# A GRU and ternary FFN kernel: the preceding rows placed first, a shifted read of the transposed state at each pass's first step, and GpSimd's Newton steps split in halves over steps 41 to 49

**Profiler page.** One profiled execution on the slowest core, in us unless ns is written; L12 is line 12 of the kernel. 1 busy time (PEld: TensorE's weight loads), 2 busy tenths in 40 slices (PEclk: granted clock), 3 DMA queues, 4 the chain that ended last, 5 costly groups with the idle time before them and its releaser, 6 DMA issues.

```text
span 236.9 us, 8068 instructions; the slowest of 8 cores (234.2 to 236.9 us)
## 1 busy us (share of the span) xinstructions
PE 176.8 (75%) x3238; PEld 114.6 (48%) x3238; DVE 169.4 (71%) x481; ACT 146.7 (62%) x379; POOL 112.2 (47%) x237
## 2 busy tenths in 40 slices
PE   7979989948497777778877767874634838985990
PEld 2434334425386665567666656663423623442450
DVE  1016788888888988887888898776548875679940
ACT  2001687878668887885767798746565565858610
POOL 2012553455656535555655555447777334474100
PEclk9999999997889999999999999999596555899797
DMA  4999999910001665500044454000000000000011
GB/s 88 267 336 315 293 299 234 321 67 3 3 0 60 163 175 157 165 10 4 3 181 160 157 144 170 4 5 17 15 13 11 17 13 9 0 0 4 0 44 54
DMA packets 9223, 23.59 MB, mean 100 GB/s; under 512 B 1100, under 2 KB 3028, under 8 KB 9052
## 3 DMA queue, kind: packets, MB, share of 16 engines
q1 hardware_dynamic: 9120, 23.00, 32.2%
q10 hardware_dynamic: 60, 0.03, 0.0%
HBM read 21.98 MB, written 0.52 MB: 95 GB/s over the span
## 4 chain that ended last, share of the span: by engine, by line
DVE 27%; PE 22%; POOL 20%; issue 15%; ACT 9%; DMA 4%; SPq 1%; POOLq 1%; DVEq 0%; ACTq 0%
PE banks L725 6%; DVE change_flat L1119 6%; POOL room_a L474 5%; POOL share_old L464 5%; POOL states L484 4%; PE banks L688 4%; DMA stage<-w_ih 4%; PE banks L746 4%; DVE whh_lo L1168 3%; PE banks L642 3%; DVE change_hi L1123 2%; DVE banks L1094 2%; DVE share_new L1102 2%; ACT banks L907 2%; DVE gates L1076 2%
## 5 line engine op out<-in xcount | busy, mean ns | idle before, releaser
L688 PE MATMUL banks<-whh_hi,change_hi 128*32 128x256 f16 x640 | 26.5, 289 | 37.3 <-DVE change_hi L1123 37.3
L484 POOL TENSOR_TENSOR states<-share_new,share_old 128x128 f32<-128x128 f32 x50 | 23.0, 461 | 38.8 <-DVE change_flat L1119 36.3
L688 PEld LDWEIGHTS banks<-whh_hi,change_hi 128*32 128x32 f16 x640 | 13.9, 99 | 46.4 <-DVE change_hi L1123 44.5
L1010 ACT ACTIVATE raw<-raw,at 128x512 f32<-128x512 f32 x48 | 31.8, 712 | 0.0
L897 ACT ACTIVATE reset<-banks 128x128 f32<-128x128 f32 x47 | 13.0, 276 | 30.2 <-PE banks L688 30.1
L464 POOL TENSOR_TENSOR share_old<-update,states 128x128 f32<-128x128 f32 x45 | 20.7, 460 | 23.0 <-ACT update L899 22.6
L642 PE MATMUL banks<-stage 128*32 128x384 f32 x320 | 27.7, 487 | 1.4 <-DMA stage<-w_ih 1.4
L671 PE MATMUL banks<-gates,identf 128*128 128x256 f32 x60 | 23.4, 476 | 0.0
L1181 DVE TENSOR_SCALAR stage<-raw 128x512 bf16<-128x512 f32 x48 | 23.1, 482 | 0.0
L1003 ACT ACTIVATE scr<-raw 128x512 f32<-128x512 f32 x35 | 21.6, 622 | 0.1
L902 ACT ACTIVATE keep_new<-update,sc 128x128 f32<-128x128 f32 x50 | 20.1, 403 | 1.8
(11 more groups left out here) (173 smaller groups left out, 391.2 us busy)
## 6 DMA issues: line engine op xcount, KB each, us to landing
raw<-w SPq DMA_DIRECT2D x24, 512.0 KB, 4.6
stage<-w_ih SPq DMA_DIRECT2D x4, 768.0 KB, 12.5
stage<-w_hh SPq DMA_DIRECT2D x3, 768.0 KB, 17.0
gains<-g SPq DMA_DIRECT2D x1, 1024.0 KB, 21.2
stage<-w_hh SPq DMA_DIRECT2D x2, 384.0 KB, 19.5
stage<-x_t SPq DMA_DIRECT2D x1, 640.0 KB, 7.0
gains<-g SPq DMA_DIRECT2D x2, 256.0 KB, 20.1
stage<-x_res SPq DMA_DIRECT2D x1, 512.0 KB, 7.4
```

Source lines behind the costliest of these rows:

```text
L484: pool.tensor_tensor(states[:, place(t), :], share_new[:, t % 2, :], share_old[:, :], ALU.add)\
L688: last = pe.matmul(all_sums(t)[tile(j), HN:UPDATE, :], state[:, tile(k)], w[:, k, j, 0:2 * P], start=False, stop=False, skip_group_check=True)
L1010: act.activation(raw[:, piece(m)], raw[:, piece(m)], ACT.Tanh, scale=at[:, 1, i:i + 1])\
```

**Starting point.**

- time, median of 3 runs: 239.13 us (238.53 to 239.43)
- profiled execution, its own time: 239.02 us
- span of its slowest core (core 3): 236.9 us (cores 234.2 to 236.9)
- PE / DVE / ACT / POOL busy on core 3: 75% / 71% / 62% / 47%
- mean granted clock of TensorE on core 3: 0.907
- chain that ended last: DVE 27%, PE 22%, POOL 20%, issue 15%, ACT 9%

**Task.**

```python
def cell(h, x):
    gi = x @ W_ih + b_ih
    gh = h @ W_hh + b_hh
    r = sigmoid(i_r + h_r)
    z = sigmoid(i_z + h_z)
    n = tanh(i_n + r * h_n)
    return (1 - z) * n + z * h

def linear_bit(x, w, g):
    xq = act_quant(rmsnorm(x, g))                       # scale 127 / max|x|
    s = mean(abs(w))
    wq = round(tanh(w / (s + EPS))) * arctanh(s)        # ternary weights
    return einsum('bsd,od->bso', xq, wq)

h = silu(linear_bit(s, w1, g1)) * linear_bit(s, w2, g2)
out = x + linear_bit(h, w3, g3)                         # s: the GRU's states
```

**Modification.** The tokens that precede a core's own now fill rows 0 to 5, and its own rows 6 to 31, so that the neighbour is always the row below in number. The transposed state gets two columns in front, and the products of a pass's first step read it one column behind (`input_of`). That state is now formed as in any other step, from `share_new` and `share_old` (or `old_less`). So that the column read at the edge of a tile is zero, the last step of a pass closes the last row of each tile: its update gate gets a bias of -1e30 and its `keep_new` becomes 0. A given start state is added by GpSimd at step 9 (`with_given`) and taken from the base again (`base_less_given`). `shift` and `new_start` stay; they feed `starts` alone. The seven halves of GpSimd's Newton steps are at t = 41, 42, 43, 44, 47, 48, 49, the eighth behind the loop; its `pow` is replaced by a DVE `reciprocal` between halves. `inv_rms` of block 0 moves from step 45 to 46.

```diff
-        change_hi = sb("change_hi", [P, RING, P], F16)
+        change_ring = sb("change_hi", [P, RING, 2 + P], F16)
+        change_hi, change_behind = change_ring[:, :, 2:], change_ring[:, :, 1:1 + P]
...
+        def input_of(t):
+            return (change_behind if t and place(t) == 0 else change_hi)[:, t % RING, :]
...
+        def hands_on(t, mode):
+            return mode != "full" and place(t) == STEPS - 1 and t + 1 < MAIN
...
+        ROOT_AT = (LOG, LOG + 1, LOG + 2, LOG + 3, LOG + 6, LOG + 7, LOG + 8)
+        ROOT_TANH_AT = (LOG + 2, LOG + 4, LOG + 8)
...
-            def less_base(t, first, s, kept=0):
+            def less_base(t, s, kept=0):
-                if not first:
-                    pool.wait_ge(old_done, t + 1)
+                pool.wait_ge(old_done, t + 1)
                 at_least(pool, base_kept, kept)
-                if first:
-                    pool.tensor_tensor(old_less[:, :], h_own, base[:, s, :], ALU.subtract).then_inc(less_done, 1)
-                else:
...
+            def with_given(t):
+                pool.wait_ge(old_done, t + 1)
+                pool.tensor_tensor(old_less[:, :], share_old[:, :], h_ahead, ALU.add).then_inc(less_done, 1)
+            def base_less_given():
+                pool.wait_ge(base_kept, 1)
+                pool.tensor_tensor(base[:, 0, :], base[:, 0, :], h_ahead, ALU.subtract).then_inc(base_kept, 1)
...
+            def next_root(n, part):
+                if part == 0:
+                    pool.wait_ge(root_tanh, n)
+                    chain(pool.tensor_tensor(at[:, 5, :], at[:, 4, :], at[:, 4, :], ALU.mult))
+                    chain(pool.tensor_scalar(at[:, 6, :], at[:, 5, :], -1.0, 1.0, ALU.mult, ALU.add))
+                    chain(pool.tensor_tensor(at[:, 8, :], at[:, 0, :], at[:, 4, :], ALU.subtract))
+                else:
+                    pool.wait_ge(inverse_done, n + 1)
+                    chain(pool.tensor_tensor(at[:, 9, :], at[:, 8, :], at[:, 7, :], ALU.mult))
+                    pool.wait_ge(root_done, n)
+                    pool.tensor_tensor(at[:, 11 if n == NEWTON else 3, :], at[:, 3, :], at[:, 9, :], ALU.add)\
+                        .then_inc(root_done, 1)
...
-                if t == LOG:
-                    first_root()
-                if LOG < t <= LOG + NEWTON:
-                    next_root(t - LOG)
+                if t in ROOT_AT:
+                    root(ROOT_AT.index(t))
                 if t == GAINS:
                     token_gains(ffn, 0)
+                if t == GAINS + 1:
+                    inv_rms(ffn, 0, 0, 0, 1)
+            root(2 * NEWTON + 1)
...
-                first = t > 0 and s == 0
-                if first:
-                    dve.wait_ge(shift_ps, (t + SKIPPED) // STEPS)
-                else:
-                    dve.wait_ge(new_done, t)
+                dve.wait_ge(new_done, t)
...
-                dve.tensor_tensor(flat, shift_bank[:, 0:P] if first else share_new[:, (t - 1) % 2, :],
-                                  old_less[:, :] if differs(mode) else h_own if first else share_old[:, :], ALU.add)\
+                dve.tensor_tensor(flat, share_new[:, (t - 1) % 2, :],
+                                  old_less[:, :] if differs(mode) or t == BASE else share_old[:, :], ALU.add)\
                     .then_inc(flat_done, 1)
...
+            def root_inverse(n):
+                dve.wait_ge(root_chain, ROOT_LINKS[n])
+                dve.reciprocal(at[:, 7, :], at[:, 6, :]).then_inc(inverse_done, 1)
```

More of the change, by code:

```diff
@@ L21 @@
 OWN = 26
+LEAD = CHUNKS - OWN
+SHUT = -1e30
 TOKENS_OWN = 256
@@ L148, in gru_ffn_program @@
         starts = sb("starts", [P, 2, P], F32)
-        h_given = sb("h_given", [P, 3, P], F32)
-        h_first, h_own, h_head = (h_given[:, i, :] for i in range(3))
+        h_given = sb("h_given", [P, 4, P], F32)
+        h_first, h_own, h_head, h_ahead = (h_given[:, i, :] for i in range(4))
         row_start = sb("row_start", [P, P], F32)
@@ L157, in gru_ffn_program @@
         by_h = sb("by_h", [P, P], BF16)
-        carry_h = sb("carry_h", [P, P], F32)
+        carry_h = sb("carry_h", [P, P + 2], F32)
+        handed_on, shut = carry_h[:, P:P + 1], carry_h[:, P + 1:P + 2]
         kconst = sb("kconst", [P, 8], F32)
@@ L165, in gru_ffn_program @@
         W_SCALE, H_SCALE, C, INV_C, INV_H, NEG_H = (sc[:, i:i + 1] for i in range(6))
-        H_MAX = sc[:, 7:8]
+        HANDED, H_MAX = sc[:, 6:7], sc[:, 7:8]
         raw = sb("raw", [P, RAW], F32)
@@ L262, in gru_ffn_program @@
         abs_dve = sem("abs_dve")
-        by_h_done, rough_done, rough_gates_done, hi_by_act, carry_in = (
-            sem(n) for n in ("by_h_done", "rough_done", "rough_gates_done", "hi_by_act", "carry_in"))
+        by_h_done, rough_done, inverse_done, rough_gates_done, hi_by_act, carry_in = (
+            sem(n) for n in ("by_h_done", "rough_done", "inverse_done", "rough_gates_done", "hi_by_act", "carry_in"))
         ffn, ffn_again = FfnSemaphores(sem, ""), FfnSemaphores(sem, "_again")
@@ L303, in rough_change, with kept_by @@
             return change_hi[:, t % RING, :].bitcast(BF16)
+        def input_of(t):
+            return (change_behind if t and place(t) == 0 else change_hi)[:, t % RING, :]
+        def kept_by(t):
+            return main_count.stored(t) + (t >= BASE)
+        def hands_on(t, mode):
+            return mode != "full" and place(t) == STEPS - 1 and t + 1 < MAIN
         def quarter(i):
@@ L336, in gru_ffn_program @@
         NEWTON = 3
+        ROOT_AT = (LOG, LOG + 1, LOG + 2, LOG + 3, LOG + 6, LOG + 7, LOG + 8)
+        ROOT_LINKS = (3, 7, 11, 15)
+        ROOT_TANH_AT = (LOG + 2, LOG + 4, LOG + 8)
         def pieces(starts_at, t):
@@ L372, in rows_of @@
         def rows_of(s, j, column, row, n, part):
-            return (htok[j][column:column + n, quarter(part)],
-                    states[part * CHUNKS + row:part * CHUNKS + row + n, s, :])
+            first = part * CHUNKS + LEAD + row
+            return htok[j][column:column + n, quarter(part)], states[first:first + n, s, :]
         ROW_LOADS = [KC * sum(j == block_of for here in SPANS for block_of, _, _, _ in here) for j in range(NBLK)]
@@ L430, in _ @@
             pool.memset(ones[:, :], 1.0)
+            pool.memset(change_ring[:, :, 0:2], 0.0)
             for i, value in enumerate((1.0 / D, 1.0 / H, EPS, -0.5, 0.0, ROUND, 1.0, -1.0)):
@@ L464, in share_of_old @@
                 pool.tensor_tensor(share_old[:, :], update, before, ALU.mult).then_inc(old_done, 1)
-            def less_base(t, first, s, kept=0):
-                if not first:
-                    pool.wait_ge(old_done, t + 1)
+            def less_base(t, s, kept=0):
+                pool.wait_ge(old_done, t + 1)
                 at_least(pool, base_kept, kept)
-                if first:
-                    pool.tensor_tensor(old_less[:, :], h_own, base[:, s, :], ALU.subtract).then_inc(less_done, 1)
-                else:
-                    pool.tensor_tensor(old_less[:, :], share_old[:, :], base[:, s, :], ALU.subtract)\
-                        .then_inc(less_done, 1)
+                pool.tensor_tensor(old_less[:, :], share_old[:, :], base[:, s, :], ALU.subtract).then_inc(less_done, 1)
+            def with_given(t):
[4 more added lines that the diff above has]
+                pool.tensor_tensor(base[:, 0, :], base[:, 0, :], h_ahead, ALU.subtract).then_inc(base_kept, 1)
             def whole_state(t, behind):
@@ L503, in chain @@
                 pool.wait_ge(root_chain, chained[0])
[L505 to L525, removed]
+            def first_root(part):
+                if part == 0:
+                    pool.wait_ge(mean_sb, 3)
+                    chain(pool.tensor_tensor(at[:, 5, :], at[:, 0, :], at[:, 0, :], ALU.mult))
+                    chain(pool.tensor_scalar(at[:, 6, :], at[:, 5, :], -9.0, 15.0, ALU.mult, ALU.add))
+                    chain(pool.tensor_scalar(at[:, 8, :], at[:, 5, :], -4.0, 15.0, ALU.mult, ALU.add))
+                else:
+                    chain(pool.tensor_tensor(at[:, 9, :], at[:, 8, :], at[:, 0, :], ALU.mult))
+                    pool.wait_ge(inverse_done, 1)
+                    pool.tensor_tensor(at[:, 3, :], at[:, 9, :], at[:, 7, :], ALU.mult).then_inc(root_done, 1)
@@ L527, in inv_rms, with root @@
+            def root(k):
+                if k < 2:
+                    first_root(k)
+                else:
+                    next_root(k // 2, k % 2)
             def inv_rms(S, j, width, src, dst):
@@ L547, in token_gains @@
                 pool.tensor_tensor(xg[j][:, 1, :], htok[j], g2r, ALU.mult).then_inc(S.xg_b, 1)
-                inv_rms(S, j, 0, 0, 1)
             def rest_of_ffn(S):
                 token_gains(S, 1)
+                inv_rms(S, 1, 0, 0, 1)
                 if S is ffn:
@@ L578, in _ @@
                 if t + 1 < MAIN and differs(kind(t + 1)):
-                    less_base(t, place(t + 1) == 0, place(t + 1), main_count.stored(t + 1 - STEPS))
```

(90 more changed lines are left out.)

**Estimate beforehand.** The prediction took one step's loop (DVE's input, products, sigmoids, GpSimd's share_old and old_less, DVE again) as the bound; 1.8 + 4.3 + 0.6 = 6.7 us saved takes 239.1 to 232.4 us, range 229.9 to 235.2.

**After the run.** Change in run time: -2.3%.

The changed kernel takes 233.5 us (median) against 239.28 us for the kernel before; the ratio is 0.977, with a 95% interval of 0.974 to 0.980: by the ratio 5.6 us less, within the predicted range and 1.1 us above the predicted 232.4. Some executions of every kernel here run with one or more cores at a lower mean TensorE clock (mostly 0.78 to 0.85, where all others have at least 0.877) and take longer; an execution without such cores is called undisturbed here, and the ratios leave most of the others out, but not all.

The account below looks back on a forecast made before the run.

Parts of the forecast that it names:

- The first steps of the passes: Steps 20, 30 and 40, where DVE's input no longer needs the shift: 0.6 us saved each, 1.8 us.
- Step 10: First step of a pass: gains nearly nothing, since its first products waited for ScalarE's last slice of whh_hi.
- Newton steps: Steps 41 to 44: half of GpSimd's six extra instructions should fit its idle time before share_old; 4.3 us saved.
- The clock question: Granted clock in steps 41 to 44: full clock frees 5.5 us, a clock that stays low only about 3 us.
- Steps 45 and 46: inv_rms leaves step 45, but ScalarE waited for row loads there, so most is given back: 0.6 us saved.
- The tail: Last half of Newton and the DVE reciprocals hide beside TensorE's transposes: 0.
- The way to end slower: Transposed state's two-column offset slows transposes and weight loads from step 3: 9.4 us, ending at 241.8; slower by over 0.5%: 0.04.

**Why the prediction was right, and where it missed.**

The main cause of the 5.6 us is GpSimd's time in steps 41 to 44 of the last pass. Counted from one step's new share of the state on DVE to the next one's, as all steps are counted here, it lengthened steps 43 to 46. Each of the four used to hold a whole Newton step, six small operations with a pow of about 1 us, between `states` and the next `share_old`. In halves, with DVE's reciprocal in place of pow, two or three operations fit into the time in which GpSimd waited for the update gate anyway. Steps 43 to 45 went from 13.23 to 9.34 us (median of the cores), 3.9 us less, and with this part alone put into the kernel before it took 0.980 of its time (0.969 to 0.991), by the medians 234.47 against 239.24 us, 4.8 us less. The shifted read, by which a pass's first step no longer waits for TensorE's eight permutation products, is the smaller part: alone it gave 0.992 (0.986 to 0.998), and by the medians 236.42 against 239.24 us, 2.8 us less, of which steps 10 to 40 show 1.2. The gains measured alone sum to 7.6 us, and both together gave 5.7; whether they overlap, and where the rest of the shifted read's gain lies, is open.

Point by point:

- **The first steps of the passes, 1.8 us forecast.** The mechanism was right and so was nearly the size: steps 20, 30 and 40 took about 3.14 us in place of 3.70, 1.7 us in all. One thing was not foreseen. Step 29 became 0.43 us longer in every kernel with the shifted read, and in none without it. DVE started its input 0.46 us after the last operand that the profile names; what held it is not shown and stays open. Steps 11 to 40 as a whole gave 1.2 us.
- **Step 10, nearly nothing forecast.** It gave 0.3 us (4.87 to 4.56). TensorE still waited for ScalarE's last slice of the recurrent weights there, 0.50 us in the trace after.
- **Newton steps, 4.3 us forecast.** The forecast counted four steps and hedged between 5.5 us at full clock and 3 us at half clock (its own figures, four steps of 4.4 us against 3.8, give 2.4 us for the latter). The clock question went the good way: the steps up to the wait in step 46 now run at a granted clock of 1.00, where it had been down to 0.60. But only three of the four steps gave their time back, 3.9 us.
- **Steps 45 and 46, 0.6 us forecast: this is the step that failed.** The forecast saw ScalarE wait 1.34 us for the loads of the finished rows there, held that a faster pace does not bring them sooner, and still booked 0.6 us and the whole of the fourth Newton step. In the kernel before that wait was hidden: it ended at 178.29 us, and the products that ScalarE needed next began at 178.32, held back by GpSimd's Newton step. With that step gone, the products began at 172.07 us and the loads landed at 174.78, and the wait was laid bare. Step 46 became 0.3 us longer in place of shorter (5.62 to 5.94), and with the Newton halves alone 0.9 us longer (6.50). Where the block's work began one step later, the same work made a step of 4.4 us without a wait, so the wait cost about 1.5 us. Nearly all of that is SyncE's queue. It had 20 loads to issue for steps 40 to 44 and issued them back to back from 156.84 to 173.59 us, mostly at 0.74 us each, two at 1.33 and 1.18. The last of them landed 5.6 us after the state of step 44 was complete (169.22 to 174.78); before, at the slower pace, 4.3 us (174.02 to 178.29): 1.3 us later. Steps 43 to 46 together gave 3.6 us, where 4.9 were forecast. The run that let the block's work begin one step later took 230.3 and 230.7 us, 3 us less than the change alone; it also moved one Newton half from step 47 to 45, and the two were not separated.
- **The tail, 0 forecast.** The last half of Newton now sits behind the loop, and the FFN's first products start 0.13 us later after the last step (3.54 in place of 3.41 us), but the first silu, behind ScalarE's two DMA issues and its table load, starts 5.4 us after the last step in both. This was right. The part after step 49 was even 0.9 us shorter (42.42 to 41.49), which nobody forecast. It was 0.7 us shorter with either part alone too. But it differs by over 1 us between the cores of one execution (41.3 to 42.5 us in the changed kernel), and no run isolates a cause.
- **The way to end slower**, a transposed state that starts two columns into its buffer and slows transposes and weight loads, did not appear. 16 products take 0.62 us at full clock as before, the transpose 0.31 us, and an ordinary step 3.03 us.

Pow or split? With the split kept and pow left on GpSimd, steps 43 to 45 took 10.57 us and the median core 2.0 us more in all. Of the 3.9 us, 2.7 come from the split alone and 1.2 from taking pow away; the kernel with pow was also 0.9 us shorter in step 46, as it waited less for the loads, and 1.0 us longer after the last step, where a pow now stands; that the pow is the cause there was not isolated.

The Trainium skill, page "Perfetto Trace Analysis", section 'What "DMA-bound" means', names the issuing engine's sequencer as a bound of its own, when its track is solid with DMA slices, and says that this window is descriptor generation and not data movement. This trace has such a track: SyncE's issues stand with 0.04 us between them for 16.75 us, while the DMA engines are busy 5 to 10% of these windows. What fills an issue no run here shows.

**What to carry to other kernels.**

Small operations on an engine beside the main loop cost next to nothing as long as each piece fits into the gap in which that engine waits anyway (here 3.10 to 3.12 us a step, against 3.03 without them): measure the gap, cut the work to it, and move the one dear operation (here pow) to an engine that does it in 0.13 us. Before a stretch is made faster, look for whatever runs through it at a pace of its own, such as a queue of loads: here it had pauses at the old pace and none at the new one, so that a load that took longer was not caught up, and this took back 1.3 us. A wait that costs nothing today because another one ends later is laid bare when the other goes. When a faster stretch ends in a wait, try the consumer one step later: here that was worth 3 us beside the change's 5.6.

**What the runs showed of the hardware.**

- A load of 24 to 26 rows of 512 bytes from one part of SBUF to another took SyncE mostly 0.74 us to issue, and the last of 20 landed about 1.9 us after its issue began. One or two of the 20 loads of every core took 1.0 to 1.9 us to issue. Four of them per step of 3.1 us fill the queue.
- `pow` on 3 elements a partition took GpSimd 0.86 to 1.06 us, where its other operations on the same tile took 0.19 to 0.39. DVE's reciprocal took 0.13 to 0.18 us there.
- After TensorE had idled 4.82 us the granted clock fell to 0.50, and the steps behind it took 3.8 to 4.2 us. Where it idled no longer than 2.6 us in the same place (the block's work one step later), the clock stayed at 1.00 and the step after took 3.1 us. One pause is not the whole story: in the kernel before, TensorE idled 1.33 and 2.58 us ahead of its products of steps 42 and 43, and the clock of the window 164.7 to 169.2 us was 0.60.
- 16 products whose stationary operand is read one fp16 column off (step 30, 0.62 us) took no longer than in the other steps at full clock.
